# Wider zero-row stores, weights pre-arranged, a reordered opening with idle-time matmuls, and the fetched outputs added between the dense steps

### What does this kernel compute?

```python
def xattn(k, v, q, ssm_kernel, D, head_dim):     # k = v = ctx, q = layernorm(x); 32 heads of 8
    kv = einsum('bhil,bhjl->bijhl', k_, v_)
    y = irfft(rfft(kv, 2 * L) * rfft(ssm_kernel, 2 * L))[..., :L]
    out = y + kv * D[None, None, None, :, None]
    return einsum('bijhl,bhil->bjhl', out, q_)    # back in the shape of x

def ffn(hidden_states, router_w, Wa, Wb):         # 4096 rows of 512, 8 experts of rank 128, top 2
    x = hidden_states.reshape(-1, D)
    norm = maximum(linalg.norm(x, axis=-1, keepdims=True), 1e-12)
    rw, selected = top_k(softmax(x / norm @ router_w), 2)
    rw = rw / sum(rw, axis=-1, keepdims=True)
    combine = sum(one_hot(selected, 8) * rw[..., None], axis=1)
    for e in range(8):
        out = out + combine[:, e, None] * (x @ Wa[e] @ Wb[e])

x = x + xattn(ctx, ctx, layernorm(x), ssm_kernel, D, 8)
x = x + ffn(layernorm(x), router_w, Wa, Wb)
```

### What does the change do?

Four parts. (1) The source of the zero rows becomes `xg[:, 0, :]`, so a block is stored in pieces of 2 KB (512 elements) and not of 512 bytes. (2) The host lays the router's and experts' weights out as they stand on the chip, so each partition reads one run. (3) The opening's loads are reordered, the padded taps and head 0's Toeplitz matrix move to ScalarE's queue, turning the first normed head gets a bank of its own, the router's mean moves behind unit 4 of head 0, and TensorE multiplies zeros into an unused bank before and between its first steps. (4) The fetched outputs are added between the dense steps, and stored in that order.

```diff
+def finished(s):
+    through = [(p, 0, ALL[s, p][1]) for p in range(8) if (s, p) in ALL and ALL[s, p][0] == "O" and ALL[s, p][2] == 3]
+    return sorted(through + [(i + 1, 1, h) for i, h in enumerate(fetched(s - 1))])
...
-        zeros = sb("zeros", [P, P])
+        zeros = xg[:, 0, :]
...
+        def turned_q(h):
+            return t_ps[:] if h else m_ps[:]
...
-                sp.dma_start(sorted_x[at_row:at_row + P, :].rearrange("p (n c) -> p n c", n=NB), no_row).then_inc(s_zero, 16)
+                sp.dma_start(sorted_x[at_row:at_row + P, :], zeros).then_inc(s_zero, 16)
...
             load_x(0)
+            load_c(0)
             sp.dma_start(cst[:, 0:K_UP], consts[:, 0:K_UP]).then_inc(s_first, 16)
             load_c_row(0)
-            load_c(0)
-            sp.wait_ge(s_padd, 1)
-            sp.dma_start(padded, kp).then_inc(s_padw, 16)
             load_x(1)
+            load_c(1)
+            load_c_row(1)
+            load_x(2)
+            sp.dma_start(wr[:], w_r).then_inc(s_wr, 16)
+            sp.dma_start(cst[:, K_UP:NK], consts[:, K_UP:NK]).then_inc(s_const, 16)
+            load_x_turned(0)
+            load_x(3)
             sp.wait_ge(s_padw, 16)
-            load_toeplitz(0)
-            load_c_row(1)
-            load_c(1)
-            sp.dma_start(wr[:], w_r.rearrange("(c p) e -> p c e", p=P)).then_inc(s_wr, 16)
-            sp.dma_start(cst[:, K_UP:NK], consts[:, K_UP:NK]).then_inc(s_const, 16)
-            load_x(2)
-            load_x_turned(0)
-            for h in range(3, 8):
-                load_x(h)
...
-                    sp.dma_start(wa[:, :, n, :], w_a[:, n * P:(n + 1) * P, :].rearrange("e p n -> p e n")).then_inc(s_wa, 16)
+                    sp.dma_start(wa[:, 2 * n:2 * n + 2], w_a[:, 2 * n:2 * n + 2]).then_inc(s_wa, 16)
...
-                    sp.dma_start(wb[:, part], w_b[part].rearrange("e p n -> p e n")).then_inc(s_wb, 16)
+                    sp.dma_start(wb[:, 2 * n:2 * n + 2], w_b[:, 2 * n:2 * n + 2]).then_inc(s_wb, 16)
...
+                if s == 0:
+                    for h in range(4, 8):
+                        load_x(h)
...
-                    for d in ended_all(w):
-                        store_all(d)
-                    for h in fetched(w - 1):
-                        store(h)
+                    for p, some, h in finished(w):
+                        if some:
+                            store(h)
+                        else:
+                            store_all(h)
...
+            act.wait_ge(s_padd, 1)
+            act.dma_start(padded, kp).then_inc(s_padw, 16)
             moments1(0, 0)
+            act.wait_ge(s_padw, 16)
+            act.dma_start(toep[:, 0, :], bass.AP(padded.tensor, 1, [[1, P], [1, L]])).then_inc(s_t[0], 16)
             norm_q(0)
...
             def turn_q(h):
                 pe.wait_ge(s_qn, h + 1)
-                if h < ALONE:
+                if 0 < h < ALONE:
                     pe.wait_ge(s_d0, h + 1)
...
+            def router_mean():
+                pe.wait_ge(s_wr, 16)
+                pe.wait_ge(s_const, 16)
+                pe.wait_ge(s_qev, 2)
+                for n in range(NB):
+                    mean = pe.matmul(m_ps[:, 0:E], ones, wr[:, n, :], start=(n == 0), stop=(n == NB - 1), skip_group_check=True)
+                mean.then_inc(s_mean, 1)
+
+            def keep_at_work(n):
+                for _ in range(n):
+                    pe.matmul(o_ps[:, 0:P], zeros[:, 0:P], zeros[:, 0:P], start=True, stop=True, skip_group_check=True)
+
+            pe.wait_ge(s_set, 2)
+            keep_at_work(9)
             pe.wait_ge(s_first, 16)
             turn_c(0)
+            keep_at_work(1)
             turn_q(0)
+            keep_at_work(4)
             convolve(0, 0)
             convolve(0, 1)
-            pe.wait_ge(s_wr, 16)
-            pe.wait_ge(s_const, 16)
-            for n in range(NB):
-                mean = pe.matmul(m_ps[:, 0:E], ones, wr[:, n, :], start=(n == 0), stop=(n == NB - 1), skip_group_check=True)
-            mean.then_inc(s_mean, 1)
...
                 if this:
                     convolve(s, 4)
+                if s == 0:
+                    router_mean()
...
                     elif kind == "O" and i == 3:
                         add_all(d)
+                    if 1 <= p <= len(fetched(s - 1)):
+                        combine(fetched(s - 1)[p - 1])
...
+                if s == 0 and n == 16:
+                    centre_router()
...
                 all_experts(s)
-                for h in fetched(s - 1):
-                    combine(h)
```

More of the change, by code:

```diff
@@ L178 @@
 END = max(SLOTS, len(GATHER) + 1, max(s for s, p in ALL) + 1)
-def ended_all(s):
-    return [ALL[s, p][1] for p in range(8) if (s, p) in ALL and ALL[s, p][0] == "O" and ALL[s, p][2] == 3]
+def finished(s):
+    through = [(p, 0, ALL[s, p][1]) for p in range(8) if (s, p) in ALL and ALL[s, p][0] == "O" and ALL[s, p][2] == 3]
+    return sorted(through + [(i + 1, 1, h) for i, h in enumerate(fetched(s - 1))])
 EARLY = sum(len(some) for some in GATHER[:H + 1])
@@ L375, in _ @@
             rows = {}
-            no_row = zeros[:].unsqueeze(1).to_broadcast([P, NB, P])
             def load_x(h):
@@ L460, in weights @@
                 if 0 <= n < NB and inner == 0:
-                    sp.dma_start(wa[:, :, n, :], w_a[:, n * P:(n + 1) * P, :].rearrange("e p n -> p e n")).then_inc(s_wa, 16)
+                    sp.dma_start(wa[:, 2 * n:2 * n + 2], w_a[:, 2 * n:2 * n + 2]).then_inc(s_wa, 16)
                 elif 0 <= n < NB:
-                    part = slice(2 * n, 2 * n + 2)
-                    sp.dma_start(wb[:, part], w_b[part].rearrange("e p n -> p e n")).then_inc(s_wb, 16)
+                    sp.dma_start(wb[:, 2 * n:2 * n + 2], w_b[:, 2 * n:2 * n + 2]).then_inc(s_wb, 16)
                 for block in range(2 * (s - 2), 2 * (s - 2) + 2):
@@ L551, in _ @@
             nc.gpsimd.memset(minus_half[:], -0.5).then_inc(s_set, 1)
-            nc.gpsimd.memset(zeros[:], 0.0).then_inc(s_set, 1)
+            nc.gpsimd.memset(zeros, 0.0).then_inc(s_set, 1)
             nc.gpsimd.memset(rstd1[:, 0:1], 1.0).then_inc(s_set, 1)
@@ L581, in q_out @@
                     act.wait_ge(s_wt, NU * (h - 1))
-                src = t_ps[:].rearrange("p (n c) -> p n c", n=NB)
+                src = turned_q(h).rearrange("p (n c) -> p n c", n=NB)
                 nc.scalar.copy(qs[:, h % 2, :, D0:D4], src).then_inc(s_qev, 1)
@@ L772, in turn_c @@
                     pe.wait_ge(s_x2, h - 2)
-                elif h:
+                elif h == 2:
                     pe.wait_ge(s_qev, 2 * h)
+                elif h == 1:
+                    pe.wait_ge(s_d0, 1)
                 for n in range(NB):
@@ L781, in turn_q @@
                 pe.wait_ge(s_qn, h + 1)
-                if h < ALONE:
+                if 0 < h < ALONE:
                     pe.wait_ge(s_d0, h + 1)
-                else:
+                elif h:
                     pe.wait_ge(s_x2, h - 2)
                 for n in range(NB):
-                    turned = pe.matmul(t_ps[:, n * P:(n + 1) * P], qn[:, n * P:(n + 1) * P], ident, start=(n == 0),
+                    turned = pe.matmul(turned_q(h)[:, n * P:(n + 1) * P], qn[:, n * P:(n + 1) * P], ident, start=(n == 0),
                                        stop=(n == NB - 1), is_transpose=True, skip_group_check=True)
@@ L1370, in _, with centre_router @@
             weigh(0, 1)
-            dve.wait_ge(s_mean, 1)
-            nc.vector.scalar_tensor_tensor(wr_c[:], m_ps[:, 0:E].unsqueeze(1).to_broadcast([P, NB, E]), -1.0 / L, wr[:], ALU.mult, ALU.add)\
-                .then_inc(s_wrc, 1)
+            def centre_router():
+                dve.wait_ge(s_mean, 1)
+                nc.vector.scalar_tensor_tensor(wr_c[:], m_ps[:, 0:E].unsqueeze(1).to_broadcast([P, NB, E]), -1.0 / L, wr[:], ALU.mult, ALU.add)\
+                    .then_inc(s_wrc, 1)
             def small(s, n):
@@ L1515 @@
     ins = {"x_t": by_head, "x_turned": x_turned, "c_t": c_t, "c_flat": c_flat, "taps": np.concatenate([np.asarray(L0_xattn_ssm_kernel), np.asarray(L0_xattn_D).reshape(H, 1)], axis=1),
-           "w_r": np.asarray(L0_ffn_router_w),
-           "w_a": np.asarray(L0_ffn_Wa), "w_b": np.asarray(L0_ffn_Wb), "consts": consts}
+           "w_r": np.asarray(L0_ffn_router_w).reshape(NB, P, E).transpose(1, 0, 2),
+           "w_a": np.asarray(L0_ffn_Wa).reshape(E, NB, P, RANK).transpose(2, 0, 1, 3), "w_b": np.asarray(L0_ffn_Wb).transpose(1, 0, 2), "consts": consts}
     nc = bacc.Bacc("TRN2", target_bir_lowering=False, num_devices=1)
```

### Where does the old version spend its time?

How to read it: one execution, slowest core, us unless ns; L and a number is a source line. 1 busy time by engine, 2 the same in 40 slices (tenths; PEclk the granted TensorE clock), 3 DMA queues, 4 the chain that set the end, 5 groups by cost and what they waited for, 6 DMA issues and landing times.

```text
span 665.4 us, 10971 instructions
## 1 busy us (share of the span) xinstructions
PE 632.9 (95%) x3260; PEld 481.4 (72%) x3260; DVE 497.9 (75%) x1075; ACT 337.1 (51%) x877; POOL 198.0 (30%) x189
## 2 busy tenths in 40 slices
PE   4999998998999998999999999999999899999994
PEld 3887786876778777788787888788787666765442
DVE  3899997997999999998777897778884333700157
ACT  4565454543555544655566565554454754753010
POOL 1002173055228217501700043101600377100760
PEclk9999998999999999999999999999999999999998
DMA  8445678569356345544754456443633599985683
GB/s 251 143 149 149 201 220 268 180 177 301 97 153 233 96 138 159 193 132 134 230 171 153 140 176 217 149 125 120 238 116 102 188 375 373 343 271 217 193 281 142
DMA packets 85688, 127.96 MB, mean 192 GB/s; under 512 B 8000, under 2 KB 40384, under 8 KB 85632
## 3 DMA queue, kind: packets, MB, share of 16 engines
q1 hardware_dynamic: 76672, 97.91, 47.0%
q0 software_dynamic: 8960, 29.37, 12.4%
HBM read 79.72 MB, written 47.53 MB: 191 GB/s over the span
## 4 chain that ended last, share of the span: by engine, by line
PE 71%; DVE 16%; issue 7%; DMA 5%; SPq 1%; ACT 1%; DVEq 0%; ACTq 0%
PE y L802 25%; PE h_ps L871 9%; PE o_ps L891 9%; PE xg_ps L852 4%; PE y L943 4%; PE y L916 4%; DVE weighted L1127 3%; PE m_ps L826 3%; DMA weighted<-in_x_turned_dram 2%; PE o_ps L802 2%; PE xg_ps L802 2%; PE t_ps L776 2%; DVE weighted L1122 2%; PE t_ps L813 2%; DVE weighted L1110 2%
## 5 line engine op out<-in xcount | busy, mean ns | idle before, releaser
L802 PE MATMUL y<-pair,toep 128*128 128x256 f32 (+1 forms) x904 | 240.9, 408 | 0.6 <-DMA toep<-padded_taps 0.6
L802 PEld LDWEIGHTS y<-pair,toep 128*128 128x128 f32 x904 | 165.2, 193 | 36.2 <-DMA toep<-padded_taps 1.0
L507 POOL TENSOR_TENSOR rstd<-ve,minus_half 128x2 f32<-128x2 f32 (+2 forms) x26 | 27.1, 1041 | 301.3 <-DVE ve L1039 301.2
L871 PEld LDWEIGHTS h_ps<-wa,xg_turned 128*128 128x128 f32 x560 | 70.7, 191 | 29.8 <-issue 28.1
L532 POOL DMA_INDIRECT sorted_rows<-xn,slot_of x56 | 73.1, 1306 | 26.3 <-issue 14.9
L871 PE MATMUL h_ps<-wa,xg_turned 128*128 x560 | 75.8, 278 | 0.3 <-ACT xg_turned L651 0.2
L651 ACT COPY xg_turned<-xg_ps 128x512 f32<-128x512 f32 x70 | 41.2, 588 | 64.6 <-PE xg_ps L852 64.0
L891 PE MATMUL o_ps<-wb,hidden_turned 128*128 x140 | 72.7, 601 | 0.0
L1127 DVE TENSOR_TENSOR weighted<-weighted 128x768 f32<-128x768 f32 x64 | 60.7, 948 | 12.3 <-issue 9.7
L1110 DVE TENSOR_TENSOR weighted<-y,qs 128x320 f32<-128x320 f32 x78 | 37.8, 484 | 41.0 <-PE y L802 40.6
L1122 DVE TENSOR_TENSOR weighted<-weighted 128x768 f32<-128x768 f32 x64 | 60.6, 947 | 1.5 <-ACT weighted L589 1.1
(11 more groups left out here) (145 smaller groups left out, 1032.3 us busy)
## 6 DMA issues: line engine op xcount, KB each, us to landing
xg<-sorted_rows SPq DMA_DIRECT2D x70, 256.0 KB, 3.9
outputs<-yo SPq DMA_DIRECT2D x70, 256.0 KB, 3.1
c_in<-in_c_t_dram SPq DMA_DIRECT2D x32, 352.0 KB, 4.8
x<-in_x_t_dram SPq DMA_DIRECT2D x32, 256.0 KB, 5.3
toep<-padded_taps SPq DMA_DIRECT2D x32, 256.0 KB, 4.3
weighted<-in_x_turned_dram SPq DMA_DIRECT2D x32, 256.0 KB, 3.3
out_dram<-x SPq DMA_DIRECT2D x32, 256.0 KB, 3.0
sorted_rows<-zeros SPq DMA_DIRECT2D x23, 256.0 KB, 6.4
```

The lines of the kernel that those rows point to most:

```text
L507: nc.gpsimd.tensor_tensor(out, base, minus_half[:, 0:n], ALU.pow).then_inc(done, 1)
L802: product = pe.matmul(unit_ps[bank_of(no)][:, 0:hi - lo], toep[:, h % 2, (r - n) * P:(r - n + 1) * P], pair[:, h % 2, n, lo:hi], start=(n ...
L871: product = pe.matmul(h_ps[:, 0:RANK], xgt[:, n * P:(n + 1) * P], wa_flat[:, bass.ds(offsets[t] + n * RANK, RANK)], start=(n == 0), stop=( ...
```

### What were the times without the change?

| | |
|---|---|
| median of 3 runs | 668.96 us (668.54 to 671.11) |
| profiled execution: its own time, span | 667.21 us, 665.4 us |
| busy PE, DVE, ACT, POOL | 632.9 us (95%), 497.9 (75%), 337.1 (51%), 198.0 (30%) |
| DVE's idle time before L1127 (the add of `x_turned`), by the page's groups | 12.3 us, of which "issue" 9.7 |
| waits of L1127 on "issue" | 9.7 us in 3 times, longest 4.5 |
| share of the chain that ended last by `x_turned`'s load | 2% |
| `sorted_rows<-zeros`, 23 stores of 256 KB, issue to landing | 6.4 us |
| `outputs<-yo`, 70 stores of 256 KB, issue to landing | 3.1 us |
| packets under 2 KB | 40384 of 85688 |
| load of `toep` for head 0: issued, first use | 6.76 us, 11.06 us |

### What was predicted before the run?

With TensorE busy for 95% of the span, the prediction saw gains only where waits leave it idle or slow: 4 + 7 + 5.5 = 16.5 us, so 652.5 us, 8 times in 10 between 645 and 660.

### Faster or slower?

The kernel now needs 1.5% less time.

The changed kernel takes 658.3 us (median of 4 runs, 657.52 to 659.95) beside 669.49 us for the kernel before (4 runs): a ratio of 0.9845, 95% interval 0.9816 to 0.9875, which is 10.4 us less (8.4 to 12.3). The profiled execution took 659.95 us with a span of 658.0 us.

The account below looks back on a forecast made before the run.

Parts of the forecast that it names:

- the opening: Up to the first unit behind the router's mean: less waiting, mean and slow matmuls, 1 us given back; 4 us.
- the middle: Stretches where rows are scattered: 2 KB zero stores and weights in long runs bring the turned input in time; 7 us.
- the end: After the last dense sum: four heads' adds of fetched outputs run during the last dense products, one store remains; 5.5 us.
- 2 us of slow matmuls: In the opening, before the first unit behind the router's mean: some 2 us of slow matmuls taken away.

### Why was the prediction right in direction and too large in size?

The prediction said 652.5 us from three terms: 4 us in the opening, 7 us in the middle, 5.5 us at the end. The kernel went from 669.49 to 658.3 us, and two of the three terms explain it. Each part of the change alone, on the kernel before, measured: the end 6.6 us less (4.0 to 9.2), the opening 3.6 us less (2.3 to 5.0), the wider zero stores with the weights' layout 0 (ratio 1.0002, 0.998 to 1.0024). Their sum, 10.2 us (give or take 3.3), matches the whole: 10.4 us (8.4 to 12.3). The measured time still lies within the stated 645 to 660 us, but that is owed to the width of the range, for one of the three terms gave nothing.

The main cause of the measured gain is the end. Before, VectorE added four heads of fetched outputs behind the last dense sum, 657.07 to 662.94 us, and the span ended 8.9 us after that sum began. With the adds between the dense steps it ends 3.2 us after. The prediction's 5.5 us was the time of the adds behind the last sum in the trace of the kernel before, and it held: with the adds moved and nothing else, the last sum began 3.0 us earlier than before, the 3.0 us by which that execution was ahead since head 0. So no dense step on the path was late. VectorE did wait up to 2.8 us for fetched outputs between 535 and 544 us in the trace of the changed kernel, as it had waited up to 2.4 us before, but the adds from 640 us on found their data landed.

The opening's 4 us lies inside what was measured, but the steps to it were partly wrong. The change runs matmuls on zeros so that TensorE reaches its full rate early, and the prediction counted on some 2 us of slow matmuls saved. They did that for a moment: turning head 0's context took 1.13 us and not 2.05. But TensorE stood idle from 5.5 to 6.8 us and again from 8.2 to 9.8 us, where it waited for the normed head 0, and its granted clock was 0.50 (1.2 GHz) from 8.8 to 15.6 us, so that the last four of these matmuls took 1.7 us on the chain. Without any of these fourteen matmuls the changed kernel measured 658.93 us (ratio 0.986, 0.9832 to 0.9887), beside 658.3 (0.9845): no gain of theirs shows (1.0 us by the quotient, with room from 1.7 us lost to 3.7 us won). So most of what the opening won seems to be the reordering's; that taking the mean off the path is the larger part of that was not tried apart. The normed head was ready at 9.7 us and not at 7.6, for two reasons that the diff held. ScalarE now waits for the taps ahead of its first function, so its table load of 1.28 us starts at 3.25 us and not at 0.73, and its first function at 4.55 and not at 3.74. And VectorE's products (1.75 us from 6.45) now run when GpSimd takes its power, which took 1.93 us and not 0.56. The Trainium skill, "SBUF — State Buffer", section "Who interferes with whom", says that a VectorE instruction with two inputs in SBUF contends with a GpSimd instruction that reads SBUF; the trace agrees, since the power ran from 6.68 to 8.61 us beside VectorE's two products from 6.45 to 8.54, while it took 0.56 us in the kernel before with VectorE idle, and 0.55 us later in the same trace beside a VectorE instruction that reads one of its inputs from PSUM.

Those 2 us of slow matmuls were not wholly the change's to win. The old opening did its mean and turning in 1.85 and 1.91 us in one execution and, in the kernel with only the adds moved, in 1.03 and 0.99 in another, and head 0 was ready 3.0 us earlier in the second, 2.4 of them by the rate. How the 3.6 us divides between the rate and the path is therefore not settled by single traces.

The step that failed is the middle. The prediction read: zero stores land in 6.4 us where stores of the same size in 2 KB pieces land in 3.1, so wider pieces would halve them and bring the turned input in time, 7 us. But the two medians are from different places. The zero stores are issued in the crowded slots, between the weights and the scatter; with 2 KB pieces they landed in 6.1 us with the stores and the weights' layout alone, and head 6's turned input in 9.3 us instead of 9.5. The Trainium skill, "DMA: Bandwidth & Descriptors", section "Specifications", gives 512 bytes as the least transfer that runs at line rate; these landings, 6.4 us with pieces of 512 bytes and 6.1 with pieces of 2 KB, agree. What makes the load late is the bytes in flight ahead of it: from 94.9 to 104.2 us the trace of the kernel after moves 335 to 458 GB/s in every slice of 0.3 us. When the zeros and weights were moved, byte for byte and piece for piece, to slots without a scatter, that load landed in 5.9 us, head 6's wait fell from 4.28 to 0.52 us, and the kernel took 652.06 us, 5.6 us less than the kernel after (2.6 to 8.7). So most of the 7 us that the prediction saw were there to be won, but by when the bytes move and not by how they are cut.

The 2 us by which heads 10 and 14 waited less in the trace of the kernel after are not shown to be the stores' doing: before they waited 4.48 and 1.11 us, with the stores and weights alone 4.12 and 1.18, and with the new opening alone 3.40 us and not at all. With the whole change but the matmuls on zeros they waited 3.98 and 1.11. Why these waits differ so from one execution to another stays open.

### What carries over to other kernels?

A transfer's time from issue to landing in a busy stretch can be mostly its place in the queue of bytes, as here; before crediting wider pieces, compare it with a transfer of the same stretch, and look at the GB/s there. If they are near the highest that the trace shows anywhere, move bytes to another time. And work that stands behind the last dependent step of a program, on an engine that idles before it, was here the surest gain to read from the trace, since its inputs had landed in time.

### What did the runs show of the hardware?

- One and the same opening did its mean and turning at half rate in one execution (1.85 and 1.91 us from 14.3 us on) and at the full rate in another (1.03 and 0.99 us from 13.6 us on). Head 0 was ready 3.0 us earlier in the second, 2.4 us of that by the rate. The whole new opening measured 3.6 us, so a single trace of an opening can be off by nearly as much as the effect that is looked for.
- Stores in small pieces held up the issue of what stands behind them on SyncE's queue: the load of head 6's turned input took 2.52 us to issue behind 512-byte stores and 0.55 us behind 2 KB ones, and landed 9.5 and 9.3 us after its issue.
- Matmuls on zeros won nothing that could be measured: the granted clock fell from 1.00 to 0.50 at 8.8 us, 0.6 us into a pause of 1.6 us in front of the first normed head and behind an earlier pause of 1.3 us, and the ones behind the pause took 1.7 us on the chain.
- With zeros, weights, loads and the scatter together, the DMA engines moved 335 to 458 GB/s for 9.3 us at a stretch. One 256 KB load took 9.6 us to land in it, beside a median of 3.6 us over all heads, and 5.9 us with some 1 MB less ahead of it.
